# First LayerNorm's sums taken from VectorE's residual and its squares on ScalarE, with every engine's order written out

**Trace summary.** How to read it: one execution, slowest core, us unless ns; L and a number is a source line. 1 busy time by engine, 2 the same in 40 slices (tenths; PEclk the granted TensorE clock), 3 DMA queues, 4 the chain that set the end, 5 groups by cost and what they waited for, 6 DMA issues and landing times.

```text
span 188.6 us, 3964 instructions
## 1 busy us (share of the span) xinstructions
PE 180.3 (96%) x1372; PEld 173.2 (92%) x1372; DVE 154.2 (82%) x349; ACT 121.6 (64%) x277; POOL 61.0 (32%) x88
## 2 busy tenths in 40 slices
PE   7999779999999999999999999999999999999990
PEld 7877669999999999999999999999999999999980
DVE  0289999997999996998979896998879899875254
ACT  3477535796356973688376963687377857664960
POOL 1022057029300481009500581009500470261352
PEclk9999999999999999999999999999999999999999
DMA  6993104001200000500014000300012001001003
GB/s 205 379 411 107 58 1 141 0 5 43 96 3 0 0 0 3 165 3 3 0 41 133 0 0 3 111 2 3 0 55 56 5 0 56 5 0 56 3 0 111
DMA packets 7269, 10.69 MB, mean 57 GB/s; under 512 B 721, under 2 KB 5202, under 8 KB 6994
## 3 DMA queue, kind: packets, MB, share of 16 engines
q1 hardware_dynamic: 6962, 9.92, 15.1%
q10 hardware_dynamic: 288, 0.52, 0.8%
HBM read 8.34 MB, written 2.10 MB: 55 GB/s over the span
## 4 chain that ended last, share of the span: by engine, by line
PE 88%; DVE 7%; issue 2%; POOL 1%; POOLq 0%; ACT 0%; DVEq 0%
PE bank L257 12%; PE bank L462 8%; PE bank L463 8%; PE bank L470 8%; PE bank L361 7%; PE bank L261 6%; PE bank L398 4%; PE spectrum L398 3%; PE spectrum L399 3%; PE spectrum L402 3%; PE bank L399 3%; PE bank L402 3%; PE bank L301 3%; PE spectrum L257 3%; PE bank L267 2%; PE bank L391 2%
## 5 line engine op out<-in xcount | busy, mean ns | idle before, releaser
L973 POOL TENSOR_TENSOR h_lo<-h_f,h_hi 128x512 fp32r<-128x512 f32 x16 | 20.7, 1295 | 87.5 <-ACT h_hi L592 72.4
L463 PE MATMUL bank<-w_lo,h_hi 128*128 128x256 f32 x128 | 31.7, 281 | 0.0
L462 PE MATMUL bank<-w_hi,h_hi 128*128 128x256 f32 x128 | 31.7, 281 | 0.0
L707 DVE SCALAR_TENSOR_TENSOR acc<-pad,cols,acc 128x256 f32<-128x256 f32 x64 | 26.2, 476 | 1.5 <-ACT acc L541 1.5
L462 PEld LDWEIGHTS bank<-w_hi,h_hi 128*128 128x128 f32 x128 | 24.1, 188 | 0.0
L463 PEld LDWEIGHTS bank<-w_lo,h_hi 128*128 128x128 f32 x128 | 24.1, 188 | 0.0
L470 PE MATMUL bank<-w_hi,h_lo 128*128 128x256 f32 x128 | 22.1, 285 | 0.0
L735 DVE TENSOR_TENSOR M<-spectrum,H 128x1024 f32<-128x1024 f32 x16 | 19.4, 1210 | 0.0
L470 PEld LDWEIGHTS bank<-w_hi,h_lo 128*128 128x128 f32 x128 | 17.8, 189 | 0.1
L541 ACT ACTIVATE acc<-pad,cols 128x256 f32<-128x256 f32 x32 | 17.1, 592 | 0.0
L530 ACT ACTIVATE pad<-bank,cols 128x256 f32<-128x256 f32 x32 | 13.3, 467 | 5.8 <-PE bank L301 3.8
(11 more groups left out here) (141 smaller groups left out, 528.0 us busy)
## 6 DMA issues: line engine op xcount, KB each, us to landing
w_f<-w_in SPq DMA_DIRECT2D x2, 1024.0 KB, 8.6
u_fa<-uT_in SPq DMA_DIRECT2D x4, 256.0 KB, 3.6
u_fb<-uT_in SPq DMA_DIRECT2D x4, 256.0 KB, 3.6
x_fa<-u_in SPq DMA_DIRECT2D x4, 256.0 KB, 3.1
x_fb<-u_in SPq DMA_DIRECT2D x4, 256.0 KB, 2.9
out<-r2a SPq DMA_DIRECT2D x4, 256.0 KB, 2.2
out<-r2b SPq DMA_DIRECT2D x3, 256.0 KB, 2.2
wqkv_f<-wqkvT_in ACTq DMA_DIRECT2D x2, 256.0 KB, 3.9
```

The source lines that it names most:

```text
L462: pe.matmul(FFN[t][:, 0, :], h_hi[:, f, ts], w2_hi[:, fs], start=f == 0, stop=False)
L463: last = pe.matmul(FFN[t][:, 0, :], h_hi[:, f, ts], w2_lo[:, fs], start=False, stop=False)
L707: dve.scalar_tensor_tensor(out=a, in0=pad[:, m, e, tap:tap + L], scalar=cols[:, wcol:wcol + 1], in1=a, op0=ALU.mult, op1=ALU.add).then_inc ...
L973: pool.tensor_tensor(h_lo[:, 2 * g:2 * g + 2, :], h_f[:, POOL_PAIRS.index(g), :, :], h_hi[:, 2 * g:2 * g + 2, :], ALU.subtract).then_inc(h ...
```

**Starting point.**

- time, median of 3 runs: 190.51 us (189.55 to 190.66)
- profiled execution: time 190.38 us, span 188.6 us
- TensorE busy: 180.3 us, 96% of the span, 1372 products
- VectorE busy: 154.2 us, 82%
- ScalarE busy: 121.6 us, 64%
- GpSimd busy: 61.0 us, 32%
- granted TensorE clock: 0.998
- chain that ended last: PE 88%, DVE 7%, issue 2%

**Task.**

```python
def _layernorm(x, axis=-1, eps=1e-05):
    m = jnp.mean(x, axis=axis, keepdims=True)
    v = jnp.var(x, axis=axis, keepdims=True)
    return (x - m) / jnp.sqrt(v + eps)

# x: (8, 256, 256); float32
def attn(u):
    q, k, v = (u @ W.T + b for W, b in qkv)       # then transposed to (8, D, L)
    q = dwconv(q, convq_w, convq_b)               # 3 taps, causal
    k = dwconv(k, convk_w, convk_b)
    kv = k * v
    y = irfft(rfft(kv, 2 * L) * rfft(ssm_kernel, 2 * L))[..., :L]
    y = (y + kv * D_skip) * q
    return y.T @ Wo.T + bo

def ffn(x):                                        # capacity 0.5 of S = 512, so all 256 rows are taken
    weights = sigmoid(x @ router_weight + router_bias)
    return x + (gelu(x @ w1 + b1) @ w2 + b2) * weights

x = _layernorm(x + attn(x))
x = _layernorm(x + ffn(x))                         # ffn(x) holds its own residual
```

**Change tried.**

- `residual1` is two `scalar_tensor_tensor`, one for each half of 128 rows, which also accumulate the rows' sums; one `tensor_scalar` makes the negative mean from them. `bn_stats` and `bn_aggr` of the first LayerNorm go.
- A new step of ScalarE, `spread1`, squares the centred residual with an accumulated sum for each half. `deviation1` on GpSimd makes the variance from it, then the power and the shift as before.
- `norm1_last` uses scale and shift.
- ScalarE's evacuations and last taps can be placed one half at a time; `qkv_ready` counts two for each projection. Their waits ask for both.
- The loops over `i` give way to written lists, and their order differs: on SyncE the loads at the start; on ScalarE and GpSimd most of the steps; on VectorE part of them; on TensorE the down products, of which half 1 now comes first, and the place of the last ones. TensorE's list up to `ffn_up(0, 3)` has the order of before.

```diff
             def residual1(s):
...
-                dve.tensor_tensor(r1[:, :, :], ATT[:, :, :], x_f[s % 2][:, :, :], ALU.add).then_inc(r1_ready, 1)
-
-            def stats_1(s):
-                dve.wait_ge(r1_ready, s + 1)
+                after(dve, neg_mean1_done, s)
                 for t in range(NT):
-                    dve.bn_stats(stats1[:, t, :], r1[:, t, :]).then_inc(stat1_done, 1)
-
-            def aggregate1(s):
-                for t in range(NT):
-                    dve.wait_ge(stat1_done, 2 * s + t + 1)
-                    dve.bn_aggr(mean_var1[:, t, :], stats1[:, t, :]).then_inc(aggr1_done, 1)
-                dve.wait_ge(aggr1_done, 2 * s + 2)
+                    dve.scalar_tensor_tensor(out=r1[:, t, :], in0=ATT[:, t, :], scalar=1.0, in1=x_f[s % 2][:, t, :],
+                                             op0=ALU.mult, op1=ALU.add,
+                                             accum_out=sum1[:, t:t + 1]).then_inc(r1_ready, 1)
+                dve.wait_ge(r1_ready, 2 * s + 2)
                 after(dve, shift1_done, s)
-                dve.tensor_scalar(neg_mean1[:, :], mean_var1[:, :, 0], -1.0, None, ALU.mult)
-                dve.tensor_scalar(var1[:, :], mean_var1[:, :, 1], EPS, None, ALU.add).then_inc(var1_done, 1)
+                dve.tensor_scalar(neg_mean1[:, :], sum1[:, :], -1.0 / D, None, ALU.mult).then_inc(neg_mean1_done, 1)
...
+            def spread1(s):
+
+                act.wait_ge(neg_mean1_done, s + 1)
+                after(act, var1_done, s)
+                for t in range(NT):
+                    after(act, sumsq1_done, 2 * s + t)
+                    act.activation(squares1[:, :], r1[:, t, :], ACT.Square, bias=neg_mean1[:, t:t + 1],
+                                   accum_out=sumsq1[:, t:t + 1]).then_inc(sumsq1_done, 1)
...
             def deviation1(s):
+                pool.wait_ge(sumsq1_done, 2 * s + 2)
+                after(pool, rstd1_done, s)
+                pool.tensor_scalar(var1[:, :], sumsq1[:, :], 1.0 / D, EPS, ALU.mult, ALU.add).then_inc(var1_done, 1)
                 pool.wait_ge(var1_done, s + 1)
...
```

The written order, cut to the start of SyncE and VectorE, one sequence of TensorE and of ScalarE, and the end of TensorE and VectorE:

```diff
 # SyncE
+            sp.dma_start(cols[:, :], cols_in).then_inc(ld_cols, 16)
+            load_u(0)
+            sp.dma_start(wqkv_f[:, 1, :], wqkvT[:, 1, :]).then_inc(ld_wqkv[1], 16)
+            load_u(1)
+            sp.dma_start(tables[:, :], tables_in).then_inc(ld_tab, 16)
+            sp.dma_start(skip[:, :], drow).then_inc(ld_ssm, 16)
+            sp.dma_start(ssm[:, :, :], ssmT).then_inc(ld_ssm, 16)
+            sp.dma_start(wo_f[:, :], woT).then_inc(ld_wo, 16)
+            load_x(0)
...
 # TensorE
+            attention_out(2)
+            forward(3)
+            down_hi(1, 1, 0)
+            down_hi(1, 0, 0)
+            down_hi(1, 1, 1)
+            down_hi(1, 0, 1)
+            down_lo(1, 1, 0)
+            down_hi(1, 0, 2)
+            project(4, 0)
+            down_hi(1, 1, 2)
+            down_lo(1, 1, 1)
+            down_hi(1, 1, 3)
+            project(4, 1)
+            down_lo(1, 1, 2)
+            down_lo(1, 0, 0)
+            down_lo(1, 1, 3)
+            transpose_x1(2)
+            down_lo(1, 0, 1)
+            down_hi(1, 0, 3)
+            down_lo(1, 0, 2)
+            project(4, 2)
+            ffn_up_first(2)
+            inverse(3)
+            ffn_up(2, 2)
+            transpose_kv(4)
+            down_lo(1, 0, 3)
+            ffn_up(2, 3)
+            attention_out(3)
...
+            down_lo(7, 1, 3)
+            down_lo(7, 0, 1)
+            down_hi(7, 0, 3)
+            down_lo(7, 0, 2)
+            down_lo(7, 0, 3)
 # ScalarE
+            gelu(1, 3)
+            spread2(0)
+            spread1(2)
+            split_u(5)
+            split_h(1, 3)
+            last_tap(3, 1, 0)
+            make_gate(1)
+            evacuate(4, 0, 0)
+            norm1(2)
+            evacuate(4, 0, 1)
+            split_x1T(2)
...
 # VectorE
+            add_skip()
+            conv(0, 0)
+            make_kv(0)
+            rest_wqkv(0)
+            rest_wqkv(2)
+            set_cols()
+            turn_filter(0)
+            turn_filter(1)
+            filter_products(0, 0)
+            filter_products(0, 1)
+            filter_sums(0, 1)
+            filter_sums(0, 0)
+            add_share(0, 1)
+            add_share(0, 0)
+            conv(1, 0)
+            conv(0, 1)
+            make_kv(1)
+            gate_y(0)
+            rest_wqkv(1)
+            rest(tab_hi_done, tab_lo[:, :], tables[:, 0:2 * P], tab_hi[:, :], tab_lo_done)
+            split_kvT(1)
+            residual1(0)
...
+            residual2(7, 1)
+            tail_stats(1)
+            residual2(7, 0)
+            tail_stats(0)
+            tail_norm(1)
+            tail_norm(0)
```

More of the change, by code:

```diff
@@ L208, in load_x @@
             def load_x(s):
[L209 removed]
+                after(sp, r1_ready, 2 * (s - 1))
                 sp.dma_start(x_f[s % 2][:, :, :], x_rows[s]).then_inc(ld_x[s % 2], 16)
@@ L242, in _ @@
+            load_u(7)
+            load_x(6)
+            store(1)
+            load_x(7)
+            store(2)
+            store(3)
+            store(4)
+            store(5)
+            store(6)
             for t in range(NT):
@@ new lines, in _ @@
+            project(0, 0)
+            project(0, 1)
+            project(0, 2)
+            filters(0)
+            transpose_kv(0)
+            filters(1)
+            forward(0)
+            project(1, 0)
+            project(1, 1)
+            project(1, 2)
+            inverse(0)
+            transpose_kv(1)
+            attention_out(0)
+            forward(1)
+            project(2, 0)
+            project(2, 1)
+            transpose_x1(0)
+            project(2, 2)
+            ffn_up_first(0)
@@ new lines, in _ @@
+            inverse(1)
+            ffn_up(0, 2)
+            transpose_kv(2)
+            ffn_up(0, 3)
+            attention_out(1)
+            forward(2)
+            down_hi(0, 1, 0)
+            down_hi(0, 0, 0)
+            down_hi(0, 1, 1)
+            down_hi(0, 0, 1)
+            down_lo(0, 1, 0)
+            down_hi(0, 0, 2)
+            project(3, 0)
+            down_hi(0, 1, 2)
+            down_lo(0, 1, 1)
+            down_hi(0, 1, 3)
+            project(3, 1)
+            down_lo(0, 1, 2)
@@ new lines, in _ @@
+            down_lo(2, 0, 0)
+            down_lo(2, 1, 3)
+            transpose_x1(3)
+            down_lo(2, 0, 1)
+            down_hi(2, 0, 3)
+            down_lo(2, 0, 2)
+            project(5, 2)
+            ffn_up_first(3)
+            inverse(4)
+            ffn_up(3, 2)
+            transpose_kv(5)
+            down_lo(2, 0, 3)
+            ffn_up(3, 3)
+            attention_out(4)
+            forward(5)
+            down_hi(3, 1, 0)
+            down_hi(3, 0, 0)
+            down_hi(3, 1, 1)
@@ new lines, in _ @@
+            down_hi(3, 0, 1)
+            down_lo(3, 1, 0)
+            down_hi(3, 0, 2)
+            project(6, 0)
+            down_hi(3, 1, 2)
+            down_lo(3, 1, 1)
+            down_hi(3, 1, 3)
+            project(6, 1)
+            down_lo(3, 1, 2)
+            down_lo(3, 0, 0)
+            down_lo(3, 1, 3)
+            transpose_x1(4)
+            down_lo(3, 0, 1)
+            down_hi(3, 0, 3)
+            down_lo(3, 0, 2)
+            project(6, 2)
+            ffn_up_first(4)
+            inverse(5)
@@ new lines, in _ @@
+            ffn_up(4, 2)
+            transpose_kv(6)
+            down_lo(3, 0, 3)
+            ffn_up(4, 3)
+            attention_out(5)
+            forward(6)
+            down_hi(4, 1, 0)
+            down_hi(4, 0, 0)
+            down_hi(4, 1, 1)
+            down_hi(4, 0, 1)
+            down_lo(4, 1, 0)
+            down_hi(4, 0, 2)
+            project(7, 0)
+            down_hi(4, 1, 2)
+            down_lo(4, 1, 1)
+            down_hi(4, 1, 3)
+            project(7, 1)
+            down_lo(4, 1, 2)
@@ new lines, in _ @@
+            down_lo(4, 0, 0)
+            down_lo(4, 1, 3)
+            transpose_x1(5)
+            down_lo(4, 0, 1)
+            down_hi(4, 0, 3)
+            down_lo(4, 0, 2)
+            project(7, 2)
+            ffn_up_first(5)
+            inverse(6)
+            ffn_up(5, 2)
+            transpose_kv(7)
+            down_lo(4, 0, 3)
+            ffn_up(5, 3)
+            attention_out(6)
+            forward(7)
+            down_hi(5, 1, 0)
+            down_hi(5, 0, 0)
+            down_hi(5, 1, 1)
@@ new lines, in _ @@
+            down_hi(5, 0, 1)
+            down_lo(5, 1, 0)
+            down_hi(5, 0, 2)
+            down_hi(5, 1, 2)
+            down_lo(5, 1, 1)
+            down_hi(5, 1, 3)
+            down_lo(5, 1, 2)
+            down_lo(5, 0, 0)
+            down_lo(5, 1, 3)
+            transpose_x1(6)
+            down_lo(5, 0, 1)
+            down_hi(5, 0, 3)
+            down_lo(5, 0, 2)
+            ffn_up_first(6)
+            inverse(7)
+            ffn_up(6, 2)
+            down_lo(5, 0, 3)
+            ffn_up(6, 3)
@@ new lines, in _ @@
+            attention_out(7)
```

(339 more changed lines are left out.)

363 lines of the change are left out of this document (163 added, 200 removed).

**Outcome.** Run time went up by 1.6%.

The changed kernel takes 193.08 us (median of 4 runs, 192.51 to 193.62) where the kernel before takes 190.58 us (4 runs of the same job): ratio 1.0157, 95% interval 1.0125 to 1.0190. The profiled execution took 192.67 us, its span is 190.9 us, against 190.38 and 188.6 us before. So it is 2.5 us slower by the medians and 2.3 us by the profiled executions.

A forecast was written before the change was run, and what follows sets the result against it. TensorE was taken to bound the kernel, so only start and end could move: 190.5 + 1.0 (first x1) + 0.3 (last sequence) + 0.4 (last stores) - 0.4 (earlier loads) = 191.8 us, range 190.0 to 193.3.

The forecast's parts named there:

- TensorE is full in the middle: Middle of the kernel: TensorE busy 20.00 us in a window of 20, products unchanged, so it can only stay or get worse.
- VectorE's relief buys nothing there: Middle: VectorE loses bn_stats, bn_aggr and one small operation per sequence, but already has idle time, so no gain.
- the longer chain shows in the first sequence: Start: x1 of sequence 0 comes about 1.0 us later and TensorE idles for it; later sequences except the last hide it.
- The estimate of 3.0 us from residual to variance ready: First sequence: new chain of residual halves, mean, Squares, scaling and hand-overs takes some 3.0 us, against 1.96 us before.
- the residual's two halves, put at 1.1 us: Start of the new chain: two residual halves with their accumulator reads take about 1.1 us.
- the term of 0.4 us that earlier loads were to give back: Small gains from earlier loads, 0.4 us, set against the losses.
- The 0.3 us for the last sequence: Last sequence: no projections remain to hide the longer chain before the transposes, estimated to cost 0.3 us.
- The 0.4 us for the store: Tail: half 1 finishes first but SyncE waits for half 0, so both last stores are issued behind it; 0.4 us added.
- The rival, ScalarE's Squares opening a gap before every transposition: Squares queue in order behind GELUs, a 0.5 us gap before every transposition, 194.5 us; slower by over 1% had 0.32.
- the sum was 1.3 us: Whole kernel: 190.5 + 1.0 + 0.3 + 0.4 - 0.4 = 191.8 us.
- the range given: Whole kernel's time: 190.0 to 193.3 us around the predicted 191.8 us.
- the likeliest case, within 1%: Whole kernel: time within 1% of the kernel before, chance 0.60; faster by over 1% 0.08, slower by over 1% 0.32.

**Why the prediction had the right path and the wrong sum.**

The main cause of the slower time: the first sequence's x1 comes later, and TensorE, which has nothing else to do there, waits for it. From VectorE's first large filter product to the transposes of that x1 it takes 18.18 us instead of 16.53. With the old statistics put back into the written orders (with TensorE's pause near 23 us filled with zero products and a late split of w1 moved in both kernels) the part from residual to transposes fell from 5.48 to 4.27 us; with GpSimd's addition of bo (the output bias) for the next sequence moved as well, the whole stretch was 16.58 us. The kernel's time fell less, from 192.96 to 192.40 and then, with the store order turned round too, 191.40 us. The 1.65 us consist of three parts, worked out from the rows:

- 0.39 us ahead of the residual: the two filter sums took 2.21 instead of 1.83 us, as they began under a GpSimd subtraction that ran until 18.46 us. With that subtraction earlier they took 1.83 us. In six traces the sums' excess over 1.83 us follows the time that the subtraction still had to run when they began: 0.38 us with 0.53 left (two traces), 0.24 with 0.38, 0.19 with 0.33, 0.12 with 0.27, none with 0.13.
- 0.70 us in the negative mean: 0.87 instead of 0.17 us, until two GpSimd subtractions had ended. With these moved behind, it took 0.17 us, and the variance was ready 2.53 instead of 3.23 us after the residual's start.
- 0.56 us that the chain through ScalarE and GpSimd is longer than the old one, whose statistics VectorE took alone (5.47 less 4.21 less 0.70).

Against them the first large filter product began 0.21 us earlier in the profiled run. To the 1.44 us that remain come 0.49 us in the tail, and 0.37 us in between: 0.15 us over four periods of 21.12 instead of 21.08 us, 0.05 between sequences 6 and 7, 0.15 from there to the last residual, and 0.02 before sequence 2 (these last two allow for two products, 0.24 us, that the written order moved behind the inverse transform). That sums to 2.3 us, the difference of the spans. The 0.15 us over four periods come with the written orders, not with the statistics: with the old ones put back they stay (84.48 against 84.33 us).

Point by point:

- That TensorE is full in the middle and VectorE's relief buys nothing there was right: 20.00 us of 20 in both kernels, while VectorE fell from 17.31 to 16.86 us.
- That the longer chain shows in the first sequence, where TensorE has no other work, was right. It was put at 1.0 us and cost 1.26, of which 0.70 were the collision and only 0.56 the chain itself. The estimate of 3.0 us from residual to variance ready, against 3.23 measured (27.59 to 30.82), came out near by luck: the residual's two halves, put at 1.1 us, took 0.82 until the negative mean began, hand-overs took 0.1 instead of 0.2, and the collision of 0.70 was left out.
- The step that failed is the term of 0.4 us that earlier loads were to give back, for which no row was named. No trace shows such a gain: TensorE's first projection begins at 4.98 us in both profiled executions. The filter products did begin 0.21 us earlier in the changed kernel, because that projection took 5.92 instead of 6.30 us, but two executions of the old orders differ by more (the first evacuation, ScalarE's copy of that projection's result, began at 7.86 and at 6.71 us). The filter landed later, not earlier (VectorE's first step on it begins at 8.87 instead of 7.32 us), and the new order on GpSimd cost 0.39 us in the filter sums. With this term and the chain, the start was forecast 0.6 us later and was 1.44 us later. Behind both errors stands the same omission: orders and durations were taken for each engine by itself, and VectorE and GpSimd hold each other up, here for 0.39 and 0.70 us.
- The 0.3 us for the last sequence were about 0.2: 0.15 by the two profiled executions, and 0.22 by the run with the old statistics put back (24.17 instead of 24.39 us from the last inverse transform to the last residual). The 0.4 us for the store, which waits for the half that is ready second, were 0.49, and with the store order turned round the tail was 4.71 us again.
- The rival, ScalarE's Squares opening a gap before every transposition, did not come: the list of TensorE's waits has x1 only once.
- So the sum was 1.3 us where 2.5 were measured by the medians; the time lies within the range given, and the likeliest case, within 1%, was not met: 1.57% slower by the ratio on record.

The rows before already held the warning. The negative mean and the new variance were like operations of two columns, and one took 413 ns in the mean, the other 158 (groups of VectorE, kernel before):

```profile
L784 DVE TENSOR_SCALAR neg_mean<-mean_var 128x2 f32<-128x2 f32 x8 | 3.3, 413 | 0.3
...
L785 DVE TENSOR_SCALAR var<-mean_var 128x2 f32<-128x2 f32 x8 | 1.3, 158 | 0.0
```

The Trainium skill, "SBUF — State Buffer", section "Who interferes with whom", says that VectorE and GpSimd share a pair of SBUF ports, which a VectorE operation with two SBUF inputs, or a tensor_scalar in a two-port mode, contends for beside a GpSimd operation that reads SBUF, and that the later one blocks until the earlier one ends. The traces agree: the sums (both inputs in SBUF) and the negative mean ended late by 0.38 and 0.70 us, while the filter product that reads PSUM and one SBUF tensor took its 1.21 us under a running GpSimd subtraction.

What stays open: with the old statistics, the addition of bo and the store order taken back, 1.9 us remained over the kernel before (191.40 against 189.54 us, both with the zero products). In the two traces, 0.83 us of it lie late in the kernel, where TensorE waits 0.5 us for a piece of h (the hidden values of the feed-forward network), which the old statistics cause in the written orders. Another 0.82 us lie ahead of the filter products, with the first evacuation at 7.54 instead of 6.71 us; the old orders alone gave 7.86 and 6.71, so that these 0.82 us come from the change is not shown, and loading the filter earlier did not move the median (191.42 us). So the experiments show the parts by their stretches of the trace; the sum of 2.5 us was not taken back in one kernel. The late load of w1 held VectorE's taps (the convolution) in two traces by 0.42 and 1.04 us; in the changed kernel's profiled run ScalarE waited 0.41 us for it and the taps did not, and how it is in its other executions was not seen.

**What to carry to other kernels.**

When a full engine sets the middle of a kernel, price a change at its start and end first, and follow there the first chain that this engine waits for. Before adding up durations along that chain, lay GpSimd's operations beside VectorE's: a row of a small operation whose mean is several times its shortest is a sign that it stood still under another engine, and moving GpSimd's work out of one such place puts it into the next. Undoing one part of a fitted order doesn't give back its price, as here 0.53 of 1.2 us were lost elsewhere.

**What the runs showed of the hardware.**

- A VectorE operation of 128x2 took 0.17 us alone and up to 1.24 us under a GpSimd subtraction of 128x512 in the changed kernel; in the steady part, where TensorE stayed full, this cost nothing that shows. One tap of 128x256 with both tensors in SBUF took 1.48 us under such a subtraction, against 0.47 in the mean.
- The granted clock after TensorE's pause near 23 us varied from trace to trace: it fell to 0.50 (1.2 GHz) for some 3 us after a pause of 1.84 us in the run with the old statistics and after one of 3.06 us in the run with the subtractions for w2 moved, and stayed at 1.00 after pauses of 1.84, 2.0, 2.2 and 2.4 us in four others.
- The beginning of the first evacuation lay between 6.71 and 7.97 us over all profiled executions (6.71 and 7.86 with the old orders), and moved all that followed, so that single profiled runs compare only from a mark behind it.
